# A mixture-of-experts transformer layer: the router's steps, the expert work and the table of tiles put at other places between the attention steps

## The chip, the cores and the metric

The kernel runs on one core of one Trainium2 chip. The metric is the device time of one execution in microseconds, as the median of the runs. Before the change it is 2489.47 us (median of 3 runs, 2486.24 to 2494.16 us).

## The reference

Sixteen sequences ("batches" below) of 512 tokens with 256 values each go through one adaptive layer-norm transformer block. `mod` is computed once from a small conditioning input.

```python
h = _layernorm(x) * (1 + ca) + sa
qkv = h @ w_qkv                       # 16 heads of 16 values
Q, K = apply_rope(Q), apply_rope(K)
attn = softmax(where(causal, (Q K^T) * 16**-0.5, -1e6))
x = x + ga * ((attn @ V) @ w_proj + b_proj)
h = _layernorm(x) * (1 + cb) + sb
scores = sigmoid(h @ router_weight.T) # 16 experts in 4 groups
# best 2 groups by the sum of their two best experts, then the best 4 experts in them
w = scores[chosen] / sum * 2.5
y = sum over the 4 chosen e of w[e] * ((silu(h @ w_gate[e].T) * (h @ w_up[e].T)) @ w_down[e].T)
x = x + gb * y
```

## The kernel before

**Order of the work.** Every engine has its own list of instructions, written out by hand, and semaphores tie the lists together. For each batch `b` there is `attention(b)` and then `tail(b)`. Attention runs over eight pairs of heads. A pair has six score steps, `step(h, k)`, three for each head. One step (`fill_both`, L556) computes scores twice: a transposed block for the exponential (into `ps_t`, L577), and, for the pair two ahead, a block `ps_s` (L583) with a mask added by a bf16 product (L587), from which VectorE takes row maxima (`row_max`, L1219 and L1216). Six of those and two short instructions (`maxima`, L1233 and L1235) give the pair's maxima. TensorE turns them (`max_rows`, L550) right after a later pair's first step, and VectorE adds them into `QT` (`maxima_in`, L1242). The two banks of `ps_s` alternate, so a score step waits for the row maximum two fills back. Every second pair has the products with V (`values`, L608).

**Tail.** The tail turns and projects the attention's output (L801 to L819), normalises, computes the router's logits (`logits`, L835), and prepares the next batch: QKV, rope, stacks, and the fills of `ps_s` for its pairs 0 and 1 (`fill_s`). VectorE puts the router's 28 steps (`route`) between the tail's row maxima; step 25 reads the ranks that TensorE computes in `rank` (L690, L694). `place_tokens` then tells GpSimd where each token goes, and `scatter` sends it there by indirect DMAs (L1775).

**Experts.** Tokens are sorted by expert in DRAM, in four parts of four batches. Once a part is complete, VectorE computes a table of tiles (`tile_table`, `table_out`, `rows_table`), TensorE turns it (`table_rows`, L703), and SyncE fills the pads with zeros (`fill_pads`, L445, 16 DMAs whose address is read into a register first). Each part then has 40 "duos" of two 128-token tiles. A duo is a slot of four pieces on TensorE: piece 0 is the transposes of the duo before (L644) and half of gate and up (four products, L635), piece 1 the other half, piece 2 the transposes of the next duo's tokens (L620), piece 3 the down product of the duo before (L653). ScalarE has `a_out`, `tanh`, `x_out`, `y_out`, VectorE has `gate` and `up` (L1250, L1257), and SyncE has `store_rows` (L430) and `load_rows` for the duo three on (L420), which waits until the duo one on has been turned.

**Where the slots lie.** `plan()` spreads the first three parts' 120 duos over the attention pairs and the tails of batches 4 to 15. The last part's 40 duos run bare, after batch 15. The results are gathered (`gather`, L1791), weighed (`weigh`) and added (`add_stream`) one batch per batch from batch 8 on; of the eight batches left over, four (16 tiles) are combined beside the last 40 duos and four after them.

**Which batch holds how many slots.** By `plan()`, batches 0 to 3 have none. Batch 4 has 3 in attention and 3 in the tail. Batches 5 to 7 and 9 to 11 have 8 and 2 (tail places 1 and 4), batch 8 has 7 and 3, batch 12 has 7 and 4, and batches 13 to 15 have 8 and 3 (places 1, 4, 7).

Of the kernel before, what the change touches and what calls it, by code (L numbers as in the profile page):

```python
# [39 lines left out]
ROUTER_STEPS = 28  # L40

# [27 lines left out]
TAIL_PLACES = (4, 1)  # L69
MORE_PLACES = (7, 3)  # L70
BEGIN_PAIR = 4
END_PAIR = 3
SECOND_IN_PAIR = (7, 6)


def plan():

    pair_slots, tail_slot, combines = {}, {}, {}
    for k in range(1, len(PARTS)):
        first, end, last = PART_FIRST[k], PART_FIRST[k] + PARTS[k], k + 1 == len(PARTS)  # L80
        pairs = [(b, p) for b in range(first, end) for p in range(PAIRS) if b > first or p > BEGIN_PAIR]
# [3 lines left out]
        wanted += [(b, PAIRS, u) for u in TAIL_PLACES for b in range(first, end)]  # L85
        wanted += [(b, PAIRS, u) for u in MORE_PLACES for b in range(first, end)]
        wanted += [(b, p, 1) for p in SECOND_IN_PAIR for b in range(first, end)]
        q = FIRST_DUO[k - 1]
        for b, p, u in sorted(wanted[:DUOS[k - 1]]):
# [5 lines left out]
        assert q == FIRST_DUO[k]  # L95
    pending = list(range(BATCH))
    for b in range(PART_FIRST[2], BATCH):
        if PART_OF[pending[0]] <= PART_OF[b] - 2:
            combines[b] = pending.pop(0)
# [50 lines left out]
def build(nc, x, wqkv, wproj, bproj, rw, rbias, wex, ct, wmod, cosq, sinq, tril_bias, ident, zeros, iota, tile_no, region,  # L150
# [5 lines left out]
    with ExitStack() as ctx:  # L156
# [22 lines left out]
        mask_h = sb("mask_h", [P, 2 * P], BF16)  # L179
# [59 lines left out]
        yg = sb("yg", [P, 2, TOP_K, DIM])  # L239
# [106 lines left out]
        gathered = signals("gathered", 16 * TOP_K)  # L346
# [21 lines left out]
        def gathers_done(eng, batches):  # L368
            for i in range(2):
                eng.wait_ge(gathered[i].sem, gathered[i].at(batches * TILES // 2, 0))  # L370
# [6 lines left out]
        def _(sp):  # L377
# [97 lines left out]
            def batch(b):  # L475
# [16 lines left out]
                for p in range(PAIRS):  # L492
                    if first and p == 1:
                        fill_pads(k - 1)
                    if first and p == BEGIN_PAIR:
                        if k >= 2:
                            store_rows(FIRST_DUO[k - 1] - 1)
                        part_begin(k - 1)
                    if b in COMBINE and p in (4, 5):
                        load_residual(COMBINE[b], p - 4)  # L500
                    for q in PAIR_SLOTS.get((b, p), []):
                        slot(q)
                    if b in COMBINE and p >= 6:
                        store_out(COMBINE[b], p - 6)
                        load_residual(COMBINE[b], p - 4)
                for u in range(TAIL_SLOTS):
                    if (b, u) in TAIL_SLOT:
                        slot(TAIL_SLOT[b, u])
                    if b in COMBINE and u in (2, 4):
                        store_out(COMBINE[b], 1 + u // 2)  # L510
# [1412 lines left out]
```

## Time and profile before

| what | value |
|---|---|
| median of 3 runs | 2489.47 us |
| profiled execution, its own time | 2493.37 us |
| its span, first to last instruction | 2491.3 us |
| mean granted TensorE clock | 0.852 |
| PE (matmul) busy | 2095.4 us (84%) |
| PEld (weight load) busy | 1314.0 us (53%) |
| DVE (VectorE) busy | 1443.7 us (58%) |
| ACT (ScalarE) busy | 996.8 us (40%) |
| POOL (GpSimd) busy | 887.1 us (36%) |

The profile is of one execution. The ends of matmuls are modelled, so in the sequence of matmuls the distance from start to start is the sound number. A share of busy time over the whole span says little here, since attention, tails, bare duos and the last gathers have different limits. The mean clock of 0.852 is a mix of stretches at 2.4 GHz (1.0) and at 1.2 GHz (0.5).

### The profile page before, as it was taken

How to read it: one execution, taken by the hardware profiler on the slowest of the kernel's cores; microseconds unless marked ns; L12 is line 12 of the kernel's file. 1: busy time of each engine (PE TensorE's matmuls, PEld its weight loads, DVE VectorE, ACT ScalarE, POOL GpSimd, SP SyncE). 2: the span in 40 equal slices, each digit the busy share in tenths (PEclk: the TensorE clock that was granted, in tenths of full speed). 3: DMA queues.
4: the chain of work that ended last, by engine and by line, in shares of the span. 5: the costliest groups of instructions: out<-in, count | busy, mean ns of one | idle time of the engine just before them, and what ended most of it. 6: DMA issues, size and time to landing. Idle time of an engine off the chain costs nothing. (4 is left out here: it accounts for less than half of the span.)

```text
span 2491.3 us, 37895 instructions
## 1 busy us (share of the span) xinstructions
PE 2095.4 (84%) x11408; PEld 1314.0 (53%) x11408; DVE 1443.7 (58%) x3602; ACT 996.8 (40%) x2036; POOL 887.1 (36%) x1242
## 2 busy tenths in 40 slices
PE   6988888888899999988898999988998989648840
PEld 4454545454656555555555565554656565436520
DVE  3555556566564646466666656576666666524445
ACT  2333343423445444434344454444454544314420
POOL 1114141414141313225253443535262534343346
PEclk8676767677989898978999898989899999869975
DMA  5010101112131213124233223334232424256655
GB/s 188 1 39 30 39 31 38 38 33 79 42 113 50 95 43 98 56 68 129 77 117 98 93 72 113 91 98 123 79 115 73 130 64 130 72 161 196 189 154 142
DMA packets 172241, 223.89 MB, mean 90 GB/s; under 512 B 21872, under 2 KB 151552, under 8 KB 170512
## 3 DMA queue, kind: packets, MB, share of 16 engines
q1 hardware_dynamic: 147472, 154.33, 19.8%
q0 software_dynamic: 24576, 67.14, 8.7%
q8 instruction: 102, 1.67, 0.3%
q14 instruction: 91, 0.75, 0.1%
HBM read 129.03 MB, written 100.75 MB: 92 GB/s over the span
## 5 line engine op out<-in xcount | busy, mean ns | idle before, releaser
L974 ACT ACTIVATE probs<-ps_t 128x512 f32<-128x512 f32 (+1 forms) x768 | 399.2, 526 | 657.7 <-PE ps_t L577 650.1
L583 PE MATMUL ps_s<-KT,QT 64*128 64x256 f32 (+2 forms) x1024 | 450.1, 483 | 39.9 <-DVE mmax L1219 17.1
L577 PE MATMUL ps_t<-QT,KT 64*128 64x256 f32 (+2 forms) x1024 | 404.3, 444 | 58.6 <-DVE mmax L1219 45.6
L1219 DVE TENSOR_REDUCE mmax<-ps_s 128x1 f32<-128x512 f32 (+1 forms) x512 | 316.4, 620 | 223.3 <-PE ps_s L587 209.4
L1775 POOL DMA_INDIRECT sorted_x<-h_tok,place_u x256 | 253.8, 991 | 362.3 <-DVE place_u L1522 297.8
L635 PE MATMUL ps_m<-w_exp,hT 128*128 x1280 | 354.0, 410 | 12.4 <-issue 10.2
L1752 POOL TENSOR_SCALAR_AFFINE_SELECT probs<-probs 128x384 f32<-128x384 f32 x256 | 135.3, 529 | 546.9 <-ACT probs L974 546.2
L1791 POOL DMA_INDIRECT yg<-sorted_y,row_y x256 | 250.8, 980 | 200.8 <-DVE xc L1281 105.9
L577 PEld LDWEIGHTS ps_t<-QT,KT 64*128 64x128 f32 x1024 | 190.5, 210 | 247.6 <-issue 196.3
L635 PEld LDWEIGHTS ps_m<-w_exp,hT 128*128 128x128 f32 x1280 | 231.2, 200 | 67.5 <-issue 43.9
L583 PEld LDWEIGHTS ps_s<-KT,QT 64*128 64x128 f32 x1024 | 209.3, 227 | 81.7 <-DVE mmax L1219 35.6
L1216 DVE TENSOR_REDUCE mmax<-ps_s 128x2 f32<-128x512 f32 x256 | 176.8, 691 | 98.0 <-PE ps_s L587 94.2
L587 PE MATMUL ps_s<-mask_h,idn_h 128*128 128x128 bf16 (+1 forms) x1024 | 232.1, 272 | 0.0
L1760 POOL TENSOR_TENSOR work<-work 128x512 f32<-128x512 f32 x64 | 87.3, 1363 | 332.5 <-DVE work L1385 332.3
L608 PE MATMUL ps_o<-probs,V 128*17 128x512 f32 (+3 forms) x2048 | 177.7, 473 | 11.3 <-POOL probs L1755 11.3
L1250 DVE SCALAR_TENSOR_TENSOR gt<-gt,ps_m 128x256 f32<-128x256 f32 x160 | 66.4, 415 | 207.3 <-ACT gt L988 207.1
L587 PEld LDWEIGHTS ps_s<-mask_h,idn_h 128*128 128x128 bf16 x1024 | 81.7, 101 | 198.6 <-issue 196.0
L653 PE MATMUL ps_y<-w_exp,aT 128*128 x640 | 183.1, 411 | 2.2 <-ACT aT L964 2.2
L790 PE MATMUL ps_t<-idn,OT 128*128 128x128 f32 x1024 | 157.4, 305 | 29.4 <-ACT QT L964 13.3
L790 PEld LDWEIGHTS ps_t<-idn,OT 128*128 128x128 f32 x1024 | 130.7, 157 | 50.0 <-issue 32.1
L620 PE MATMUL ps_m<-idn,xs 128*128 128x128 f32 x640 | 104.2, 287 | 39.2 <-issue 28.1
L988 ACT ACTIVATE gt<-ps_m 128x256 f32<-128x256 f32 x160 | 61.5, 385 | 183.0 <-PE ps_m L635 183.0
(175 smaller groups left out, 2981.5 us busy)
## 6 DMA issues: line engine op xcount, KB each, us to landing
xs<-sorted_x SPq DMA_DIRECT2D x320, 128.0 KB
sorted_y<-ye SPq DMA_DIRECT2D x160, 256.0 KB
x_in<-x SPq DMA_DIRECT2D x16, 512.0 KB, 4.4
x<-x SPq DMA_DIRECT2D x16, 512.0 KB, 3.9
x_dram<-x SPq DMA_DIRECT2D x16, 512.0 KB, 5.3
sorted_x<-zeros SPq DMA_DIRECT2D x64, 128.0 KB
xc<-x_dram SPq DMA_DIRECT2D x64, 128.0 KB
y<-xc SPq DMA_DIRECT2D x64, 128.0 KB, 2.6
```

The source lines that it names most:

```text
L577: t_last = mm(t_bank[:, at:at + SEQ - q0], KT[t_rows, t_pair, kt * P:(kt + 1) * P], QT[t_rows, t_pair, q0:SEQ], start=True, stop=True)
L583: mm(s_bank[:, at:at + n], QT[s_rows, p, qt * P:(qt + 1) * P], KT[s_rows, p, 0:n], start=True, stop=False, skip_group_check=True)
L587: ins = mm(s_bank[:, lo:hi], idn_h[:], mask_h[:, 0:n], start=False, stop=True, skip_group_check=True)
L608: ins = mm(ps_o[r0:r0 + HD + 1, kt * P:SEQ], V[:, kt, h, :], probs[:, h % PROB_BUFS, KT_AT[kt]:KT_AT[kt] + n], start=kt == 0, stop=kt == T ...
L635: ins = mm(ps_m[q % 2][:, j * GATE_UP:(j + 1) * GATE_UP], hT[:, q % 2, KC * j + c, :], w_exp[:, bass.ds(offsets[q, j] + c * GATE_UP, GATE_ ...
L653: ins = mm(ps_y[:, j * DIM:(j + 1) * DIM], aT[:, q % 2, j, :], w_exp[:, bass.ds(offsets[q, j] + KC * GATE_UP, DIM)], start=True, stop=True)
L790: ins = nc.tensor.transpose(bank[:, j * P:(j + 1) * P], src[:, 2 * p:2 * p + 2, :].rearrange("p h r -> p (h r)"), idn[:])
L974: nc.scalar.activation(probs[:, h % PROB_BUFS, at:at + n], ps_t[:, f % 2, 0:n], ACT.Exp, scale=SCALE)\
L1216: ins = nc.vector.tensor_reduce(mmax[:, h, 0:2], ps_s[:, f % 2, :].rearrange("p (t n) -> p t n", t=2), AX_X, ALU.max)
L1219: ins = nc.vector.tensor_reduce(mmax[:, h, qt:qt + 1], ps_s[:, f % 2, 0:(qt + 1) * P], AX_X, ALU.max)
L1775: po.indirect_dma_start(out=sorted_x[k % 2][:, :], out_offset=bass.IndirectOffsetOnAxis(ap=place_u[:, t, j:j + 1], axis=0), in_=h2_tok[:, ...
L1791: po.indirect_dma_start(out=yg[:, n % 2, j, :], out_offset=None, in_=sorted_y[k % 2][:, :], in_offset=bass.IndirectOffsetOnAxis(ap=row_y[: ...
```

## The change

- **Slots in attention, two pieces.** Pieces 0 and 1 both come behind the second score step, pieces 2 and 3 both behind the fifth. `max_rows` now follows the first step directly. ScalarE's and VectorE's own order within a slot stays.
- **Router.** Steps 0 to 15 stay in the tail. Steps 16 to 25 go to VectorE's pairs 0 and 1 of the next batch's attention, and 26 and 27 with `place_tokens` to pair 2. `rank` goes to pair 1. The scatters go from heads 0 to 7 to heads 6 to 13.
- **Table.** In a part's first batch the table goes from the tail before to pairs 2 and 3, `table_rows` to the end of pair 3, `rows_table` to pair 6, `fill_pads` to pair 5, and the part's first slot from attention's pair 5 to tail place 4. The part before ends in pair 6.
- **Tail slots.** They take places 4 and 7, and place 1 only where more are needed. The pieces of the slot at place 7 are laid between the next batch's score fills.
- **Kept duos.** Ten duos of the third part are kept and run after batch 15's tail, while the router, scatter, pads and table of the last part are made. SyncE issues the pads between the fifth and the sixth of them.
- **Combining** starts one batch later (batch 9), so nine batches are left at the end, of which five (20 tiles) go beside the last 40 duos. `yg` has four buffers for two.
- **Mask.** For one kind of fill the keys are laid in reverse block order, so one mask product of 384 columns takes the place of two of 256 and 128.

By `plan()` batch 4 then has 2 slots, both in the tail; batches 5 and 9 have 8 + 3; 6, 7, 10, 11 and 13 have 8 + 2 (places 4 and 7); 8 and 12 have 7 + 2; 14 and 15 have 8 + 1 (place 4).

```diff
+ROUTER_PARTS = (((16,), (17,), (18,), (19,)),
+                ((20,), (21, 22), (23, 24), (25,)),
+                ((26,), (27,), (), ()))
-TAIL_PLACES = (4, 1)
-MORE_PLACES = (7, 3)
-BEGIN_PAIR = 4
-END_PAIR = 3
-SECOND_IN_PAIR = (7, 6)
+TAIL_PLACES = (4, 7)
+MORE_PLACES = (1, 3, 5, 6)
+BEGIN_PLACE = 4
+END_PAIR = 6
+RANK_PAIR = 1
+TABLE_PAIR = 3
+YG_BUFS = 4
+KEPT = 10
+GATHERS = {0: (0, 1, 2), 1: (3, 4, 5), 2: (6, 7, 8), 3: (9, 10, 11), 4: (12, 13), 5: (14, 15)}
+SCATTERS = {h: (2 * h - 12, 2 * h - 11) for h in range(6, 14)}
...
     # SyncE, after the last batch
             store_x1(LAST)
-            fill_pads(len(PARTS) - 1)
+            for i in range(KEPT):
+                if i == KEPT // 2:
+                    fill_pads(len(PARTS) - 1)
+                slot(FIRST_DUO[-1] - KEPT + i)
+            store_rows(FIRST_DUO[-1] - 1)
             part_begin(len(PARTS) - 1)
...
     # TensorE, one fill
-                        mm(s_bank[:, at:at + n], QT[s_rows, p, qt * P:(qt + 1) * P], KT[s_rows, p, 0:n],
+                        keys = KT[s_rows, p, 0:n]
+                        if qt == 1:
+                            keys = keys.rearrange("p (b n) -> p b n", b=2)[:, ::-1, :]
+                        mm(s_bank[:, at:at + n], QT[s_rows, p, qt * P:(qt + 1) * P], keys,
...
     # TensorE, attention
                     step(h0, 0)
-                    if slots:
-                        slot_piece(slots[0], 0)
                     if p + 1 < PAIRS:
                         max_rows(b, p + 1)
                     step(h0, 1)
                     if slots:
-                        slot_piece(slots[0], 1)
+                        slot_a(slots[0])
                     step(h0, 2)
...
                     step(h1, 0)
+                    if p == RANK_PAIR and b:
+                        rank(b - 1)
...
-                    elif slots:
-                        slot_piece(slots[0], 2)
                     step(h1, 1)
                     elif slots:
-                        slot_piece(slots[0], 3)
+                        slot_b(slots[0])
                     step(h1, 2)
-                    if p == 0 and b and PART_OF[b] != PART_OF[b - 1]:
+                    if p == TABLE_PAIR and b and PART_OF[b] != PART_OF[b - 1]:
+                        pe.wait_ge(ot_ready.sem, ot_ready.at(b, 1))
                         table_rows(PART_OF[b - 1])
...
     # TensorE, tail: fills of the next batch
+                for i in range(4):
+                    if more:
+                        fill_s(n, 0, 1 + i)
+                    if late is not None:
+                        slot_piece(late, i)
...
-                rank(b)
...
     # TensorE, after the last batch
+            for i in range(KEPT):
+                if i == 2:
+                    rank(LAST)
+                slot_a(FIRST_DUO[-1] - KEPT + i)
+                slot_b(FIRST_DUO[-1] - KEPT + i)
+            part_end(len(PARTS) - 2)
+            pe.wait_ge(placed.sem, placed.at(LAST, 1))
             table_rows(len(PARTS) - 1)
             part_begin(len(PARTS) - 1)
...
     # VectorE, attention (router_part(i) calls route(b - 1, *ROUTER_PARTS[p][i]))
                     if p + 1 < PAIRS:
                         maxima_in(b, p + 1)
+                    router_part(0)
                     if ahead:
                         row_max(b, p + 2, 1)
                         row_max(b, p + 2, 2)
                     if slots:
                         gate(slots[0])
+                    router_part(1)
                     if ahead:
                         row_max(b, p + 2, 3)
                     if slots:
                         up(slots[0])
+                    router_part(2)
                     if ahead:
                         row_max(b, p + 2, 4)
                         row_max(b, p + 2, 5)
                         maxima(b, p + 2)
+                    router_part(3)
+                    if p == 2 and b:
+                        place_tokens(b - 1)
+                    if first and p in (2, 3):
+                        tile_table(PART_OF[b - 1], p - 2)
...
     # VectorE, after the last batch
+            route(LAST, 16, 17, 18)
+            kept(0, 1)
+            route(LAST, *range(19, 25))
+            kept(2)
+            route(LAST, 25, 26, 27)
+            place_tokens(LAST)
+            kept(3)
+            tile_table(len(PARTS) - 1, 0)
+            tile_table(len(PARTS) - 1, 1)
+            kept(*range(4, KEPT))
             table_out(len(PARTS) - 1)
```

## Rows read from the trace of the kernel before

**Rows 1.** Windows, attentions of batches 2, 4, 6, 8, 12: length, busy us (instructions) per engine, PEclk, DMA.

```profile
310.90:381.20 70.30, 62.36 (x332) 28.83 (x332) 35.32 (x74) 28.00 (x55) 28.20 (x48) 0.70 0.10 35
...
556.70:637.10 80.40, 69.75 (x388) 35.32 (x388) 44.78 (x105) 32.65 (x66) 29.07 (x48) 0.76 0.24 76
...
827.60:909.30 81.70, 78.88 (x478) 46.62 (x477) 41.96 (x90) 41.32 (x87) 28.18 (x48) 0.92 0.23 75
1098.90:1190.60 91.70, 82.12 (x463) 46.95 (x463) 54.72 (x125) 39.94 (x83) 47.88 (x68) 0.84 0.38 116
...
1653.10:1739.50 86.40, 76.52 (x462) 43.93 (x462) 54.76 (x125) 39.57 (x83) 47.81 (x68) 0.92 0.40 122
```

**Rows 2.** Window of batch 6's tail.

```profile
909.30:963.90 54.60, 47.74 (x234) 34.48 (x235) 36.31 (x108) 20.08 (x41) 7.83 (x9) 0.84 0.20 63
```

**Rows 3.** Timeline, TensorE, a pair with a slot: start us, us, instruction, [idle before].

```profile
854.75 0.49 PE L577 MATMUL ps_t<-QT,KT 64*128 64x512 f32 x1
...
855.25 0.39 PE L644 MATMUL ps_m<-idn,gt 128*128 128x128 f32 x2
...
856.34 0.60 PE L550 MATMUL ps_s<-idn,mt 128*128 128x128 f32 x4
...
862.50 0.50 PE L577 MATMUL ps_t<-QT,KT 64*128 64x512 f32 x1
```

**Rows 4.** Timeline, VectorE, in the same pair.

```profile
855.95 0.20 DVE L1235 SCALAR_TENSOR_TENSOR mt<-mmax,mt 128x8 fp32r<-128x8 f32 x1
856.08 0.68 DVE L1219 TENSOR_REDUCE mmax<-ps_s 128x1 f32<-128x512 f32 x1
```

**Rows 5.** Timeline, TensorE, a pair without a slot, clock at 1.0.

```profile
336.08 0.47 PE L577 MATMUL ps_t<-QT,KT 64*128 64x512 f32 x1 [0.34 <-ACT probs L974]
...
337.05 0.63 PE L550 MATMUL ps_s<-idn,mt 128*128 128x128 f32 x4 [0.31 <-DVE mt L1235]
...
341.61 0.46 PE L577 MATMUL ps_t<-QT,KT 64*128 64x512 f32 x1 [0.15 <-DVE mmax L1216]
```

**Rows 6.** Timeline, VectorE, after batch 15: router step 16, `place_tokens`, table steps 1 and 11.

```profile
2176.89 0.17 DVE L1484 CAST expert_of<-i 128x16 f32<-128x16 uint32 x1
...
2181.83 0.17 DVE L1522 CAST place_u<-place 128x16 uint32<-128x16 f32 x1
...
2181.99 0.16 DVE L1542 TENSOR_TENSOR T<-counts,region 128x16 f32<-128x16 f32 x1
...
2185.21 0.16 DVE L1560 TENSOR_TENSOR table_f<-tiny 128x1 f32<-128x1 f32 x1
```

**Rows 7.** Timeline, TensorE: first fill in batch 6's tail, first step of batch 7.

```profile
947.76 0.49 PE L583 MATMUL ps_s<-KT,QT 64*128 64x512 f32 x1 [0.69 <-ACT KT L964]
...
963.91 0.76 PE L577 MATMUL ps_t<-QT,KT 64*128 64x512 f32 x1
```

**Rows 8.** Windows: batch 7's pair 0, then pair 5 of batches 6 and 14.

```profile
963.90:973.10 9.20, 9.19 (x46) 6.06 (x46) 5.47 (x11) 4.35 (x9) 2.32 (x4) 0.81 0.04 15
872.80:885.40 12.60, 10.61 (x48) 6.30 (x47) 7.56 (x20) 5.21 (x12) 2.58 (x5) 0.73 0.14 43
1978.10:1987.90 9.80, 7.81 (x48) 4.90 (x47) 7.45 (x20) 4.73 (x11) 6.05 (x9) 1.00 0.32 97
```

**Rows 9.** After batch 15's attention: its window, TensorE's first bare duo, SyncE's pads and loads.

```profile
2143.10:2214.50 71.40, 26.93 (x134) 20.83 (x134) 31.95 (x111) 8.78 (x18) 26.65 (x27) 0.70 0.34 104
...
2214.56 1.09 PE L620 MATMUL ps_m<-idn,xs 128*128 128x128 f32 x4 [28.13 <-issue]
...
2185.51 21.26 SPq L445 DMA_DIRECT2D sorted_x<-zeros  x16
2210.32 3.72 SPq L420 DMA_DIRECT2D xs<-sorted_x  x4
```

**Rows 10.** Windows: the 40 bare duos, and what follows them.

```profile
2214.50:2395.30 180.80, 154.33 (x720) 110.95 (x720) 74.21 (x175) 74.58 (x159) 53.09 (x56) 0.98 0.60 180
2395.30:2491.30 96.00, 0.00 (x0) 0.00 (x0) 44.65 (x98) 0.60 (x1) 65.52 (x64) 0.51 0.51 142
```

More of the change, by code:

```diff
@@ L80, in plan @@
         first, end, last = PART_FIRST[k], PART_FIRST[k] + PARTS[k], k + 1 == len(PARTS)
-        pairs = [(b, p) for b in range(first, end) for p in range(PAIRS) if b > first or p > BEGIN_PAIR]
+        pairs = [(b, p) for b in range(first + 1, end) for p in range(PAIRS)]
         if not last:
@@ L84, in plan @@
         wanted = [(b, p, 0) for b, p in pairs]
-        wanted += [(b, PAIRS, u) for u in TAIL_PLACES for b in range(first, end)]
-        wanted += [(b, PAIRS, u) for u in MORE_PLACES for b in range(first, end)]
-        wanted += [(b, p, 1) for p in SECOND_IN_PAIR for b in range(first, end)]
+        for u in TAIL_PLACES + MORE_PLACES:
+            wanted += [(b, PAIRS, u) for b in range(first, end) if b > first or u >= BEGIN_PLACE]
         q = FIRST_DUO[k - 1]
-        for b, p, u in sorted(wanted[:DUOS[k - 1]]):
+        for b, p, u in sorted(wanted[:DUOS[k - 1] - (KEPT if last else 0)]):
             if p == PAIRS:
@@ L368, in gathers_done @@
         def gathers_done(eng, batches):
-            for i in range(2):
-                eng.wait_ge(gathered[i].sem, gathered[i].at(batches * TILES // 2, 0))
+            for i in range(YG_BUFS):
+                eng.wait_ge(gathered[i].sem, gathered[i].at(batches * TILES // YG_BUFS, 0))
         def left_tile(s):
@@ L1199, in _ @@
                 tail(b)
+            for q in range(FIRST_DUO[-1] - KEPT, FIRST_DUO[-1]):
+                slot_a(q)
+                slot_b(q)
+            part_end(len(PARTS) - 2)
             part_begin(len(PARTS) - 1)
@@ L1361, in attention @@
                             nc.vector.tensor_copy(modA[:], mods[:, b + 1, :]).then_inc(mod_a.sem, 1)
+                    if first and p == 6:
+                        rows_table(PART_OF[b - 1])
+                    if b in COMBINE and p >= 6:
+                        weigh(COMBINE[b], 2 * p - 12)
+                        weigh(COMBINE[b], 2 * p - 11)
             def o_token(b, t):
@@ L1727, in _, with kept @@
                 tail(b)
+            def kept(*numbers):
+                for i in numbers:
+                    gate(FIRST_DUO[-1] - KEPT + i)
+                    up(FIRST_DUO[-1] - KEPT + i)
+            route(LAST, 16, 17, 18)
[8 more added lines that the diff above has]
+            kept(*range(4, KEPT))
             table_out(len(PARTS) - 1)
```

175 lines of the change are left out of this document (77 added, 98 removed).

## The prediction

> **What bounds the kernel now.** I read the windows of the attentions and tails first, then the timeline of one pair on TensorE and VectorE, then the stretch after batch 15. An attention with slots is TensorE's: busy 78.88 of 81.70 us, with VectorE at half of that; one without slots still takes 70.30 us at a clock of 0.70 [rows 1]. So a slot costs little where it fills waits and raises the clock. In a slot pair the reader should look at what covers what. The pair runs 862.50 - 854.75 = 7.75 us. The first slot piece stands between the first score step and `max_rows`, and takes 856.34 - 855.25 = 1.09 us [rows 3]. VectorE ends the maxima that `max_rows` needs at 855.95 + 0.20 = 856.15 [rows 4], so the piece fills just the time in which TensorE would have to wait. A tail is a chain of engines that wait for one another, TensorE busy 47.74 of 54.60 us [rows 2]; its last 963.91 - 947.76 = 16.15 us are fills, row maxima and router steps [rows 7]. After batch 15 TensorE sits idle 28.13 us, behind SyncE's pads (21.26 us) and then the loads [rows 9]. The bare duos are TensorE's again; the last 96.0 us are GpSimd's 64 gathers [rows 10].
>
> **The hole at `max_rows` (+58 us).** With two pieces, `max_rows` stands behind the first step at once and can start no earlier than about 856.2, 0.14 us before now. The 1.09 us piece then comes behind the second step instead. 0.95 us are lost in each such pair. Gathering the pieces saves perhaps 0.2 us of changes between product shapes, an estimate of mine. I take 0.75 us. The upper bound comes from a pair without a slot, in which `max_rows` already follows the first step: 341.61 - 336.08 = 5.53 us, with 0.31 us idle before it [rows 5]. The slot's products are 0.22 + 3 x 0.87 + 0.44 = 3.27 us (from the 1.09 us piece, two transposes and four products). Together that is 8.80 us, 1.05 more than now. The lower bound is that 0.31 us. Afterwards 86 pairs have slots, 9 of them in pair 7, which has no `max_rows`: 77 x 0.75 = +58 (from +23 to +81).
>
> The Trainium skill, "TensorE: Matmul & The Clock Gate", section "Step-by-step: what each phase is for", says that only weight loads are pulled ahead and matmuls keep program order. By that nothing behind `max_rows` fills the hole, and the sum would take 77 x 0.95 = +73 here; if products could pass, it would take nothing.
>
> **Router steps in attention (+31).** Steps 16 to 27 and the place cast take 2181.83 + 0.17 - 2176.89 = 5.1 us on VectorE, of which 0.85 is a slot's gate and up: 4.2 us per batch, fifteen times [rows 6]. Behind them on VectorE stand row maxima, and TensorE's next fills wait for these, the banks being two. Steps 17 to 25 lie in pairs 0 and 1, about 2.9 us; the pair has some 1.7 us of VectorE time to spare, but in its middle, not at row maximum 4 or behind the maxima. I take 2.3 us exposed in the 11 batches with slots and 1.5 in batches 1 to 4: 25 + 6. Bounds: nothing, and 15 x 4.2 = 63.
>
> **Tails (-65).** The fill stretch loses those steps and the ranks. VectorE is left with 12 row maxima of about 0.64 us, 0.7 for `maxima_in`, 0.8 of maxima, 1.25 of steps 14 and 15 and 0.85 of gate and up, 11.3 us; with 1.5 us of waits 12.8, against 16.15 [rows 7]. Ten tails (4 to 13): -33. The slot pieces between the fills lie in TensorE's waits there. The four tails without slots give 2.5 us each, batch 14's 1: -11. Nine tails lose the slot at place 1, which nothing covers (0.22 + 8 x 0.217 = 2.0 us by [rows 3]), and batch 12 the one at place 3: -21. Bounds -30 and -85.
>
> **Clock behind the tail (-12).** Batch 7's pair 0 takes 9.20 us at 0.81 [rows 8]. With slot work between the fills I expect 1.0 and about 7.9 us (before the losses above) in nine batches: -12, from -15 to 0.
>
> **Table (-4).** Table steps take 3.4 us of VectorE [rows 6]. They now delay pair 3's row maxima by 2.3 us, and `table_rows` makes TensorE wait about 3.4 us at the end of pair 3; each costs all, since no slot stands behind it: 5.7 us. Batches 8 and 12 also end a part in pair 6 (+1.3), lack pair 7's slot (-2.5), and I allow 3 us of low clock. From batch 6's 81.70 this makes 89.2 for each, against 91.70 and 86.40; batch 4 gets 70.3 + 5.7 = 76.0 against 80.40 [rows 1]. Sum: -2.5 + 2.8 - 4.4. Bounds -15 and +10. `rows_table` (three passes, 4.2 us) goes to pair 6, which has no row maxima: nothing. SyncE's 21.26 us of pads go to pair 5 and later, where only one store waits behind them.
>
> **The end (+27).** From batch 15's logits (2169) ten kept duos start. The router and the first four duos take turns on VectorE, so place tokens comes near 2186, and TensorE ends the fifth duo near 2192. SyncE then issues 21.26 us of pads from 2196 to 2217, and behind them stands the load for the ninth duo. TensorE runs the sixth, seventh and half of the eighth (to 2204) and waits until 2222 [rows 9]. Two and a half duos, the last downs, the turned table, then loads that take 2214.56 - 2210.32 = 4.2 us: first bare duo near 2242, for 2214.56. The scatter (16 indirect DMAs, GpSimd) ends near 2209 and is covered. Bounds +10 (pads cost half) and +35 (low clock).
>
> **Bare duos (+3).** Four more tiles are combined beside them. TensorE is not busy 26.5 us there, with 16 tiles [rows 10]; at most 1.7 us per tile, I take 0.8. Bounds 0 and 7.
>
> **At nothing.** The mask saves 256 products, but as many columns: 0 (down to -10). Four gather buffers: the last 64 gathers are issued one behind the other in 85 of those 96.0 us [rows 10], so GpSimd hides it: 0. Gathers at heads 0 to 5 and scatters at 6 to 13 are as many as before; GpSimd is busy 28 to 48 us of each attention [rows 1]. Uncovered, each gather would cost its 1.3 us.
>
> **Sum.** 58 + 31 - 65 - 12 - 4 + 27 + 3 = +38 us. Span 2491.3 + 38 = 2529; that execution took 2493.37 us in all, so 2531. Against the median, 3.9 us lower, 2489.47 + 38 = 2527.
>
> **Rivals.**
> *VectorE takes it all in its idle time (faster).* It is busy only 41.96 of 81.70 us [rows 1]. Then the hole is 0.3 us and the router free: 23 + 0 - 65 - 12 - 4 + 27 + 3 = -28, 10 more from the mask: 2451. Against it: 856.15 is the end of a chain that starts with the last fill, and its idle time lies elsewhere. It decides for faster once hole and router together cost less than 51 us. Chance 0.15.
> *The kept duos do their work (no change).* The pads land without holding the ninth load, and the end costs 5; the router costs 18: 58 + 18 - 65 - 12 - 4 + 5 + 3 = +3, 2492. Against it: SyncE has one list, and its loads stand behind the pads. Chance 0.10.
> *The clock falls (slower still).* Pair 5 takes 12.60 us at 0.73 and 9.80 at 1.00 [rows 8]. With a hole in each pair TensorE is busy about 91%, between the 89% of attentions at 0.70 and the 97% at 0.92 [rows 1]. If a third of the 86 pairs fall, 29 x 2.8 = +81: 2608. The Trainium skill, "TensorE: Matmul & The Clock Gate", section "Loop structure matters more than you think", says that waits between matmuls let the clock drop and back-to-back products keep it; that speaks against this change, and by it 2608 would be the time. Against: full-clock pairs without slots, with 1.2 us idle of 5.53, exist [rows 5]. Chance 0.15.
>
> **Numbers.** The forecast has 0.60; its own range is 2500 to 2565. Below 0.3% (7.5 us) a measurement of this kernel can't tell a difference. Faster: 0.15 and 0.02 of the second rival, 0.17. Same: 0.06 of it and 0.02 of the forecast, 0.08. Slower: 0.75. Range 2482 to 2580: it takes in the second rival and the lighter part of the third.
>
> **What would show it.** Hole: about 1 us idle before `max_rows` in slot pairs, released by VectorE's maxima, and pairs of 8.5 us for 7.75; wrong if 7.8. Router: pairs 0 and 1 near 9.5 us. Tail: the fill stretch near 12.8 us. Clock: 1.0 in pair 0. End: a wait of some 18 us in the eighth kept duo for a load, and the first bare duo about 98 us behind batch 15's attention, for 71.4. The prediction falls if the slot pairs keep their time or the wait at the end is missing.

## The result and the profile after

The changed kernel takes 2565.98 us (median of six runs, 2560.24 to 2571.37) against 2491.81 of the kernel before in the same series (six runs, 2484.79 to 2497.14). The ratio is 1.0296, with a 95% interval of 1.0276 to 1.0315: slower by 74 us. Forecast were 2527 us and 38 us, with a range up to 2565 for the main case and to 2580 in all. The profiled execution has a span of 2569.6 us, 78 more than before. The sign and the places of the losses were as forecast. The size of one was not.

The span splits as follows. "Attention" is from a batch's first score product to its first output transpose, "tail" from there to the next batch's first score product.

| part of the span | before, us | after, us | difference | forecast |
|---|---|---|---|---|
| setup | 65.8 | 63.5 | -2 | 0 |
| 16 attentions | 1266.4 | 1380.7 | +114 | +73 |
| 15 tails | 810.9 | 749.1 | -62 | -65 |
| batch 15's attention to first bare duo | 71.4 | 101.6 | +30 | +27 |
| bare duos and last gathers | 276.8 | 274.7 | -2 | +3 |

Windows of the kernel after, with the columns of [rows 1]: the attentions of batches 2, 4 and 6, batch 6's tail, the attentions of batches 8 and 12, then the stretch from batch 15's attention to the first bare duo.

```profile
312.90:389.40 76.50, 68.02 (x330) 32.29 (x330) 39.08 (x88) 28.03 (x55) 30.49 (x50) 0.65 0.10 35
565.80:646.70 80.90, 69.46 (x335) 33.20 (x336) 46.56 (x113) 28.10 (x55) 32.34 (x50) 0.63 0.20 59
836.80:927.40 90.60, 81.83 (x475) 50.15 (x476) 44.10 (x104) 40.51 (x87) 30.97 (x50) 0.91 0.28 91
927.40:976.90 49.50, 43.38 (x222) 30.53 (x222) 32.78 (x95) 20.32 (x41) 5.82 (x7) 0.93 0.10 27
1116.40:1213.80 97.40, 82.79 (x462) 50.46 (x462) 50.70 (x127) 39.21 (x84) 31.43 (x50) 0.86 0.28 89
1686.40:1783.40 97.00, 82.60 (x462) 49.99 (x462) 57.89 (x143) 39.24 (x84) 42.40 (x62) 0.86 0.35 108
2193.30:2294.90 101.60, 61.36 (x279) 46.53 (x280) 37.14 (x123) 24.07 (x50) 34.86 (x38) 0.81 0.41 129
```

Set batch 6 beside its line in [rows 1]. The attention is 8.9 us longer. TensorE's busy time rose by 2.95 us (78.88 to 81.83) with 3 matmul records fewer, and its idle time by 5.95 us (2.82 to 8.77). Two things therefore went wrong, not one. Batch 2 has no slot and is 6.2 us longer; nearly all of that is busy time, at 0.65 for 0.70. The tail is 5.1 us shorter [rows 2].

The hole, in pair 3 of batch 6 in the kernel after (TensorE, columns of [rows 3]):

```profile
870.17 0.49 PE L588 MATMUL ps_t<-QT,KT 64*128 64x512 f32 x1
...
871.60 0.63 PE L561 MATMUL ps_s<-idn,mt 128*128 128x128 f32 x4 [0.77 <-DVE mt L1252]
...
872.90 0.38 PE L658 MATMUL ps_m<-idn,gt 128*128 128x128 f32 x2
873.12 2.04 PE L649 MATMUL ps_m<-w_exp,hT 128*128 x8
...
878.99 0.49 PE L588 MATMUL ps_t<-QT,KT 64*128 64x512 f32 x1
```

Between the first step and `max_rows` TensorE is idle for 0.77 us and VectorE's maxima release it. The slot's work stands behind both and can't fill that time. The pair takes 878.99 - 870.17 = 8.82 us, for 7.75 in [rows 3]. Over the whole kernel the idle time in front of `max_rows` is one line of the view of groups, here of the kernel after and then of the kernel before:

```profile
L561 PE MATMUL ps_s<-idn,mt 128*128 128x128 f32 x512 | 99.1, 327 | 68.2 <-DVE mt L1252 65.6
```

```profile
L550 PE MATMUL ps_s<-idn,mt 128*128 128x128 f32 x512 | 99.4, 329 | 10.4 <-DVE mt L1235 9.6
```

That is 57.8 us of new idle time. Some 7 us of it stand in the tails (6.9 us for 0.2 before), and they are there without the hole too, so the hole's own share is about 51. That the forecast's price was also 58 is chance: it was 0.95 us a pair less a gain, and the idle time is 0.08 us in pair 0, 0.51 in pair 1 and 0.76 to 0.93 in pairs 2 to 6. Most of the rest of the loss is not idle time. Pairs 0 and 1 of batch 7 in the kernel after:

```profile
976.80:987.90 11.10, 10.78 (x46) 7.01 (x46) 6.38 (x15) 4.24 (x10) 1.04 (x2) 0.70 0.52 171
987.90:999.20 11.30, 10.37 (x56) 7.28 (x56) 6.57 (x17) 4.46 (x11) 1.80 (x4) 0.85 0.15 46
```

Pair 0 took 9.20 us at 0.81 in [rows 8]. I forecast 1.0 for it and 9.5 us; it has 0.70 and 11.10 us.

### The profile page after: what moved, and what is told of

Same layout as the page of the kernel before. It is cut to its first block and busy times, and to the rows that moved or that the text cites. A ratio compares the mean times of both kernels' runs of the same rounds, so it can differ in the third digit from the quotient of the medians.

```text
span 2569.6 us, 37520 instructions
## 1 busy us (share of the span) xinstructions
PE 2132.9 (83%) x11152; PEld 1341.9 (52%) x11152; DVE 1421.9 (55%) x3610; ACT 990.3 (39%) x2037; POOL 882.8 (34%) x1234
## 5 line engine op out<-in xcount | busy, mean ns | idle before, releaser
L597 PE MATMUL ps_s<-KT,QT 64*128 64x256 f32 (+2 forms) x1024 | 432.2, 465 | 13.4 <-ACT KT L978 11.1
L649 PE MATMUL ps_m<-w_exp,hT 128*128 x1280 | 384.7, 449 | 18.3 <-issue 14.5
L1824 POOL DMA_INDIRECT yg<-sorted_y,row_y x256 | 250.4, 978 | 187.8 <-issue 65.8
L649 PEld LDWEIGHTS ps_m<-w_exp,hT 128*128 128x128 f32 x1280 | 267.8, 227 | 86.8 <-issue 49.4
L597 PEld LDWEIGHTS ps_s<-KT,QT 64*128 64x128 f32 x1024 | 200.9, 218 | 56.4 <-ACT KT L978 16.9
L601 PEld LDWEIGHTS ps_s<-mask_h,idn_h 128*128 128x128 bf16 x768 | 75.5, 98 | 187.8 <-issue 183.0
L667 PE MATMUL ps_y<-w_exp,aT 128*128 x640 | 167.4, 384 | 2.4 <-ACT aT L978 2.4
L561 PE MATMUL ps_s<-idn,mt 128*128 128x128 f32 x512 | 99.1, 327 | 68.2 <-DVE mt L1252 65.6
```

What stands on the lines that cost most here:

```text
L597: mm(s_bank[:, at:at + n], QT[s_rows, p, qt * P:(qt + 1) * P], keys, start=True, stop=False, skip_group_check=True)
L601: ins = mm(s_bank[:, lo:hi], idn_h[:], mask_h[:, 0:n], start=False, stop=True, skip_group_check=True)
L649: ins = mm(ps_m[q % 2][:, j * GATE_UP:(j + 1) * GATE_UP], hT[:, q % 2, KC * j + c, :], w_exp[:, bass.ds(offsets[q, j] + c * GATE_UP, GATE_ ...
L667: ins = mm(ps_y[:, j * DIM:(j + 1) * DIM], aT[:, q % 2, j, :], w_exp[:, bass.ds(offsets[q, j] + KC * GATE_UP, DIM)], start=True, stop=True)
L1824: po.indirect_dma_start(out=yg[:, n % YG_BUFS, j, :], out_offset=None, in_=sorted_y[k % 2][:, :], in_offset=bass.IndirectOffsetOnAxis(ap=r ...
```

## The experiments

Twelve kernels ran in three series, each beside its own runs of the kernel before. Ratios are to these. "The line of `max_rows`" is the line of groups shown above. "Slot batches" are the eight batches 5 to 7, 9 to 11, 13 and 14, which have slots and no table; a time of a pair in them is the mean over the eight, in one profiled execution.

### Two pieces alone, in the kernel before (b_two)

```diff
                     step(h0, 0)
-                    if slots:
-                        slot_piece(slots[0], 0)
                     if p + 1 < PAIRS:
                         max_rows(b, p + 1)
                     step(h0, 1)
                     if slots:
-                        slot_piece(slots[0], 1)
+                        slot_a(slots[0])
...
-                    elif slots:
-                        slot_piece(slots[0], 2)
                     step(h1, 1)
...
                     elif slots:
-                        slot_piece(slots[0], 3)
+                        slot_b(slots[0])
```

> The kernel before with attention's slots in two pieces, that alone. Hole theory: about +0.95 us in each pair with a slot and max_rows, some 80 pairs, so +65 to +80 us, near 2562. Router theory: at most +20, near 2510.

Measured: 2557.73 us, ratio 1.0235 (1.0216 to 1.0254), +58 us over 2499.79. Its line of `max_rows`:

```profile
L550 PE MATMUL ps_s<-idn,mt 128*128 128x128 f32 x512 | 101.1, 332 | 58.5 <-DVE mt L1231 56.5
```

That is 48 us more idle than before, and pairs 1 to 4 of the slot batches are longer by 0.90, 0.55, 0.99 and 0.62 us. So this part of the change alone makes the kernel slower, by the amount that I had forecast for it. It leaves open why the changed kernel loses more.

### Four pieces again, in the changed kernel (a_four)

The reverse of the diff above.

> The changed kernel with attention's slots in four pieces again; nothing else undone. Hole theory (TensorE waits for VectorE's maxima at max_rows because piece 0 no longer covers that time, about 0.95 us in each of 77 pairs, and the clock falls now and then behind it): 65 to 80 us less than the changed kernel, near 2495 us. Router theory (row maxima pushed back by the router steps in pairs 0 and 1 are the main loss): at most 20 us less, near 2550.

Measured: 2475.56 us, ratio 0.9908 (0.9883 to 0.9933), further down than the 65 to 80 us expected. All the rest of the change together is therefore a gain, of 0.9%. The merge costs 1.0296 - 0.9908 = 3.9%, or 97 us here, against 58 us in the kernel before. Windows of this kernel: batch 6's attention, then its pairs 0 and 1.

```profile
816.90:898.60 81.70, 78.48 (x474) 46.51 (x474) 45.32 (x104) 41.24 (x87) 30.60 (x50) 0.94 0.31 101
816.90:826.40 9.50, 9.28 (x44) 5.88 (x44) 6.26 (x15) 4.65 (x10) 1.04 (x2) 0.82 0.59 199
826.40:835.20 8.80, 8.76 (x54) 6.04 (x54) 6.62 (x17) 4.39 (x10) 1.53 (x4) 1.00 0.22 61
```

The same matmuls with the same router steps beside them take 81.83 us of TensorE's time in two pieces and 78.48 in four. Idle are 8.77 and 3.22. Of the 8.9 us that this batch gains, 5.55 are idle time and 3.35 busy time, with a granted clock of 0.94 for 0.91. The forecast without its hole term, 2527 - 58 = 2469, is met here: 0.9908 x 2489.47 = 2467.

### The first of the two pieces ahead of `max_rows` (a_first), and piece 0 behind it (b_maxfirst)

```diff
--- a_first, against the kernel after
                     step(h0, 0)
+                    if slots:
+                        slot_a(slots[0])
                     if p + 1 < PAIRS:
                         max_rows(b, p + 1)
                     step(h0, 1)
-                    if slots:
-                        slot_a(slots[0])
--- b_maxfirst, against the kernel before
                     step(h0, 0)
-                    if slots:
-                        slot_piece(slots[0], 0)
                     if p + 1 < PAIRS:
                         max_rows(b, p + 1)
+                    if slots:
+                        slot_piece(slots[0], 0)
```

> The changed kernel with the first of the two pieces put ahead of max_rows instead of behind the second step; the pieces stay two. If the hole is what costs, this recovers it as four pieces do, 65 to 80 us less than the changed kernel (near 2495), and perhaps some us more, the products lying together. If it is the gathering of the pieces in itself that costs (row maxima, exponentials and tanh pushed back), it stays within 15 us of the changed kernel, 2550 or more.

> The kernel before with piece 0 moved behind max_rows, still ahead of the second step; four pieces as before. Hole theory: the wait at max_rows is open as in the changed kernel, but only until the maxima are there, and the piece then fills the wait for the next row maximum (0.6 us): some +25 to +50 us, near 2530. Gathering theory: nothing, within 5 us of the kernel before.

Measured: a_first 2469.14 us, ratio 0.9891 (0.9867 to 0.9914); b_maxfirst 2551.86 us, ratio 1.0229 (1.0205 to 1.0253). The piece count is not the cause. With two pieces and something ahead of `max_rows` the kernel is 1.1% faster than before; with four pieces and nothing ahead of it, 2.3% slower (+52 us, just over the +25 to +50 expected). The start of a pair in a_first:

```profile
838.53 0.49 PE L588 MATMUL ps_t<-QT,KT 64*128 64x512 f32 x1
...
839.24 1.89 PE L649 MATMUL ps_m<-w_exp,hT 128*128 x8
840.97 0.60 PE L561 MATMUL ps_s<-idn,mt 128*128 128x128 f32 x4
```

`max_rows` has no idle time in front of it, and the line for the whole kernel falls from 68.2 to 17.4 us.

### The router steps back in the tail (a_router), and the same without the hole (a_first_router)

```diff
-ROUTER_PARTS = (((16,), (17,), (18,), (19,)),
-                ((20,), (21, 22), (23, 24), (25,)),
-                ((26,), (27,), (), ()))
+ROUTER_PARTS = ()
...
-                    if p == RANK_PAIR and b:
-                        rank(b - 1)
...
+                if more:
+                    rank(b)
...
                 route(b, 15)
                 if more:
+                    route(b, 16, 17, 18)
                     row_max(n, 0, 3)
...
+                    route(b, 19, 20, 21, 22, 23, 24)
...
+                    route(b, 25, 26, 27)
+                    place_tokens(b)
```

> The changed kernel with router steps 16 to 27, the rank product and the place tokens back in the tail, where before had them; the expert work of a pair stays in two pieces. Theory A (the router steps make pairs 0 and 1 late, and together with the hole at max_rows they let the clock fall): pairs 0 and 1 of slot batches go from 11.0 and 11.3 us to about 10 and 9.3, attention loses 30 to 45 us over the kernel; the stretch of fills in the tail takes the steps back, 15 tails by 3 us, +45: 2565 to 2580 in all. Theory B (the router in attention costs nothing, all the loss is the hole): attention keeps its 90 us, the tails grow: 2566 + 45 = 2610. Theory C (the router is the larger half of the loss): attention falls by 70 us or more, 2540 or less.

> The same as the last, and the first of the two pieces stands ahead of max_rows, so that no hole is there either. If the hole and the router add up, it stands to the changed kernel with only the first piece moved (2469) as the last one stands to the changed kernel (2566). If they reinforce each other (both make the same row maxima late), the router is worth less here: attention loses only 10 to 25 us against 2469's 80 us a batch, the tails gain 45, so 2490 to 2505, slower than 2469.

Measured: a_router 2570.69 us, ratio 1.0305 (1.027 to 1.034), as slow as the changed kernel's 1.0296. a_first_router 2489.01 us, ratio 0.997 (0.9948 to 0.9991), against 0.9891 for a_first. Sums from the traces, in us:

| | hole, router in attention | hole, router in tail | no hole, router in attention | no hole, router in tail |
|---|---|---|---|---|
| 16 attentions | 1380.7 | 1316.6 | 1259.4 | 1232.1 |
| 15 tails | 749.1 | 808.2 | 763.1 | 815.3 |

Moving the router steps takes 59 us (52 without the hole) out of the tails. In attention they cost 27 us where there is no hole, and 64 where there is one. The forecast was 31. These are sums of four single executions. By the medians the move is worth 0.8% (20 us, give or take 8) without the hole and nothing with it (2 us, give or take 10). So the two costs that I added reinforce each other, but by some 17 us of the whole, give or take 13, and not by the full 37.

What the router steps cost in attention is not the wait that I forecast. TensorE's idle time in the sixteen attentions grows by 5 us without the hole (92.8 to 97.9) and by 1 with it (152.4 to 153.3). The rest is busy time, and 21.6 us of it are work that the forecast left out: the products of `rank`, which came to pair 1 with the steps. In batch 2 of the kernel after, at a granted clock of 0.5:

```profile
325.62 0.66 PE L704 MATMUL ps_o<-member,below_t 128*128 128x80 f32 x2
326.07 1.81 PE L708 MATMUL ps_o<-member,ones_t 128*128 128x64 f32 x8
327.81 0.58 PE L588 MATMUL ps_t<-QT,KT 64*128 64x256 f32 x1
```

From the start of `rank` to the next product are 2.19 us here and in batches 1, 3 and 4, and 1.17 us in the eleven others, where `rank` runs at 1.0.

### Where they meet (a_early4)

```diff
                     step(h0, 0)
+                    if slots and p <= RANK_PAIR:
+                        slot_piece(slots[0], 0)
                     if p + 1 < PAIRS:
                         max_rows(b, p + 1)
                     step(h0, 1)
-                    if slots:
+                    if slots and p <= RANK_PAIR:
+                        slot_piece(slots[0], 1)
+                    elif slots:
                         slot_a(slots[0])
...
```

The pieces 2 and 3 likewise, so that pairs 0 and 1 have four pieces and the others two.

> The changed kernel with the expert slots of pairs 0 and 1 in four pieces again, the other pairs as changed (two pieces, behind the second and the fifth step). Theory A (what the forecast missed is that the hole and the router steps meet in pairs 0 and 1 at a lower clock): these two pairs go from 11.0 and 10.4 us to 9.6 and 8.8, about -3.0 us in each of 11 batches, 2566 - 33 = 2533; pairs 2 to 6 keep their hole of 0.76 us. Theory B (each pair loses the same, wherever it lies): 2 of 7 holes go, 22 x 0.76 = 17 us, 2549.

Measured: 2516.28 us, ratio 1.011 (1.0079 to 1.0141), 46 us less than the changed kernel by the ratios (its profiled execution, with a span of 2500.7, is the fastest of its five). 22 holes of 0.76 us would be 17 us; the ones that pairs 0 and 1 really have, 0.59 us together, make 6 to 7. Its batch 6:

```profile
820.70:905.20 84.50, 76.58 (x474) 46.31 (x474) 44.49 (x104) 40.85 (x87) 30.78 (x50) 0.96 0.29 94
```

Against the changed kernel's 90.60, idle time is down by 0.85 us (8.77 to 7.92) and busy time by 5.25 us, with five holes still there. In its slot batches pair 0 takes 9.63 us and pair 1 8.78, as in a_four (9.61 and 8.75), for 11.02 and 10.42. The loss beyond the idle time thus hangs on the two pieces of pairs 0 and 1, as theory A says, and it is larger than it said (33 us): pair 6 also came down, from 11.35 to 10.11, which it had not foreseen.

The reason that theory A gives, that router steps and hole meet, holds for one of the two pairs at most. Pair 1 takes 10.81 us in a_first, which has no hole, and 7.94 in a_first_router, which has neither hole nor router steps there; with the hole and without the steps (a_router) it takes 8.78. What is dear in pair 1 is two pieces beside router steps and `rank`, wherever the first piece stands. Pair 0 has a loss from the place (11.02 us for 9.88 in a_first), though it has next to no idle time in front of `max_rows`; its clock is 0.70 for 0.81. Why the clock falls there is not shown.

### The pads in four groups (a_pads)

```diff
+PADS_AT = {i + 5: range(4 * i, 4 * i + 4) for i in range(4)}
...
-                if i == KEPT // 2:
-                    fill_pads(len(PARTS) - 1)
+                if i in PADS_AT:
+                    fill_pads(len(PARTS) - 1, PADS_AT[i])
```

with experts 0 to 3 ahead of the sixth kept duo's slot in SyncE's list, 4 to 7 ahead of the seventh's, and so on.

> The changed kernel with SyncE's 16 pads at the end issued in four groups of four, behind kept duos 5, 6, 7 and 8, in place of all behind the fifth. Theory A (SyncE issues pads and loads from one list, and 21.3 us of pads hold up the ninth load): the wait of 18.9 us in the eighth kept duo shrinks to 0 to 3 us, and the end, 101.6 us, becomes 83 to 87: 2566 - 16 = 2550. Theory B (the wait is for the load's own transfer, or for a buffer, and not for its place in the list): the wait stays, 2566.

Measured: 2560.6 us, ratio 1.0247 (1.0216 to 1.0277). The end takes 92.3 us for 101.6. What it looked like in the kernel after, on TensorE and then on SyncE:

```profile
2276.76 1.12 PE L634 MATMUL ps_m<-idn,xs 128*128 128x128 f32 x4 [18.89 <-DMA xs<-sorted_x]
...
2294.86 1.08 PE L634 MATMUL ps_m<-idn,xs 128*128 128x128 f32 x4 [4.58 <-issue]
...
2250.40 20.37 SPq L453 DMA_DIRECT2D sorted_x<-zeros  x16
2270.83 0.57 SPq L438 DMA_DIRECT2D sorted_y<-ye  x1
2272.20 1.90 SPq L428 DMA_DIRECT2D xs<-sorted_x  x2
```

SyncE issues 16 pads for 20.37 us, then a store, then the load that TensorE waits for; the load goes out at 2272.20 and TensorE goes on at 2276.76. With the pads split:

```profile
2256.62 0.66 PE L636 MATMUL ps_m<-idn,xs 128*128 128x128 f32 x4 [1.77 <-DMA xs<-sorted_x]
...
2266.02 1.11 PE L636 MATMUL ps_m<-idn,xs 128*128 128x128 f32 x4 [5.93 <-DMA xs<-sorted_x]
...
2283.16 1.09 PE L636 MATMUL ps_m<-idn,xs 128*128 128x128 f32 x4 [8.06 <-issue]
```

The place in the list was the cause (theory A), but only half of the 18.89 us comes back. Two shorter waits of 7.7 us together remain, and the last wait, before the first bare duo, grows from 4.58 to 8.06 us. In SyncE's list the last four pads now come just ahead of the last stores and that load, which is the likely reason.

### The tail's places alone, in the kernel before (b_places)

```diff
-TAIL_PLACES = (4, 1)
-MORE_PLACES = (7, 3)
+TAIL_PLACES = (4, 7)
+MORE_PLACES = (1, 3)
```

> The kernel before with the tail's duos at places 4 and 7 in all batches and at 1 and 3 in some, in place of 4 and 1 in all and 7 and 3 in some. Forecast by the changed kernel's tails: nine tails lose a slot at place 1 that nothing covers (2.0 us each) and gain one at place 7, which here stands at its old spot ahead of the fills. If place 1 is the dear one: -10 to -20 us, 2470 to 2480. If a slot costs its TensorE time wherever it stands in a tail, and the changed kernel's gain comes from the pieces between the fills: no change, 2490.

Measured: 2474.0 us, ratio 0.9923 (0.99 to 0.9946), 19 us faster. The tails give 10 of them (810.9 to 801.2) and the attentions 9, mostly in pair 5 (12.28 to 11.58), whose order nobody touched. Place 1 was dearer than place 7; how much of the 19 us it is by itself, and how much the clock, stays open.

### Two pieces with the first ahead, in the kernel before (b_first)

```diff
                     step(h0, 0)
-                    if slots:
-                        slot_piece(slots[0], 0)
+                    if slots:
+                        slot_a(slots[0])
                     if p + 1 < PAIRS:
                         max_rows(b, p + 1)
                     step(h0, 1)
-                    if slots:
-                        slot_piece(slots[0], 1)
...
```

The second piece, `slot_b`, stands behind the fifth step.

> The kernel before with two pieces, the first ahead of max_rows, the second behind the fifth step. Theory A (the grouping itself costs nothing or helps, and only the place behind the second step is dear): pairs as in the changed kernel with the first piece ahead, pair 5 near 8.9 us in place of 12.3: 2490 - 20 = 2470, not slower than before. Theory B (two pieces are worse than four in this kernel, since the first now also delays max_rows by 0.9 us): 2500 or more.

Measured: 2470.21 us, ratio 0.9898 (0.9877 to 0.9919). Two pieces are better than four also here, by 1.0%, if the first of them stands ahead of `max_rows`. Pair 1 is longer than in the kernel before, by 0.26 us (7.80 to 8.06): `max_rows` comes later. Pair 5 goes from 12.28 to 9.50 us and gives more than the others lose.

With this run the place of the first piece can be priced apart from the grouping. Putting it behind the second step and not ahead of `max_rows` costs 3.4% in the kernel before (b_first to b_two), 3.4% in the changed kernel with the router steps in the tail (a_first_router to a_router) and 4.1% in the changed kernel (a_first to the kernel after): 84, 84 and 101 us, give or take 7 to 10. The grouping, with the first piece kept ahead, gains 25 us in the kernel before and 4 in the changed one (a_four to a_first), the second not clear of noise. So the +58 of b_two is 84 - 25 within a rounding, and the 97 in the changed kernel is 101 - 4. Of the 39 us between them some 17 come from the place, and with the router steps back in the tail they are gone; some 21 come from the grouping's gain, which the changed kernel does not have. Neither share is known to better than 10 us or so.

TensorE's time in the sixteen attentions of one execution each, in us:

| kernel | in all | busy | idle |
|---|---|---|---|
| before | 1266.4 | 1170.7 | 95.7 |
| b_two | 1328.4 | 1172.7 | 155.7 |
| a_four | 1286.6 | 1192.1 | 94.5 |
| after | 1380.7 | 1227.5 | 153.3 |

The merge adds the same idle time in both kernels, 60 and 59 us. It adds 2 us of busy time in the one and 35 in the other, for the same products. By the granted clocks TensorE spends 73 us more of these attentions at 1.2 GHz in the kernel after than in a_four (455 for 382), and 14 more in b_two than in the kernel before (359 for 345). Of the 35 us, 13 lie in batches 0 to 3, which have no slot, so the edit does not touch them.

### The combinations (c_first_pads and c_mix_pads)

c_first_pads is a_first with the pads of a_pads. c_mix_pads has the four pieces in pairs 0 and 1, the first of two ahead of `max_rows` in the others, and the pads in groups of 2, 3, 3, 4 and 4 from the fifth kept duo's slot on:

```diff
                     step(h0, 0)
+                    if slots and p <= RANK_PAIR:
+                        slot_piece(slots[0], 0)
+                    elif slots:
+                        slot_a(slots[0])
                     if p + 1 < PAIRS:
                         max_rows(b, p + 1)
                     step(h0, 1)
-                    if slots:
-                        slot_a(slots[0])
+                    if slots and p <= RANK_PAIR:
+                        slot_piece(slots[0], 1)
...
```

> The changed kernel with the first of the two pieces ahead of max_rows, and the 16 pads in four groups of four behind kept duos 5 to 8. Each alone gave -97 us and, with 9 us less at the end by its trace, -12. They lie in different stretches, so they should add: 2469 - 9 = 2460, ratio to the kernel before 0.985. If the pads at the end of the run with only the pads moved were gained by chance, 2469.

> As the last, but four pieces in pairs 0 and 1 (where the router steps are), and the pads from the fourth kept duo on in groups of 2, 3, 3, 4 and 4. In the trace with the first piece ahead, pair 1 took 10.8 us in slot batches against 8.75 with four pieces: -2 us in 10 batches, and 3 to 5 us less at the end: 2460 - 24 = 2436. If the clock fall of pair 1 only moves to another pair (with four pieces everywhere pair 5 took 12.2 us, with two 8.9), it gives back all of the 20: 2456.

Measured: c_first_pads 2455.42 us, ratio 0.9845 (0.9822 to 0.9868); c_mix_pads 2447.7 us, ratio 0.9804 (0.9781 to 0.9826), beside 2494.36 of the kernel before. The first adds up as forecast. The second is the fastest of all, 2.0% faster than the kernel before and 4.8% than the changed one, though the 2436 us expected of it were not reached. Its batch 6:

```profile
824.20:901.90 77.70, 74.78 (x475) 45.98 (x475) 44.40 (x104) 39.77 (x87) 30.65 (x50) 0.97 0.30 97
```

Against c_first_pads it gained 8 us by the medians (10 by the ratios, give or take 8) where I expected 24, 20 of them of pair 1. Pair 1 did fall (10.84 to 8.76 us in the slot batches), but pair 5 rose from 8.91 to 9.31 us, and the tails from 754.5 to 759.4.

## Why the prediction failed, step by step

**The hole at `max_rows` (+58): the step that failed.** The mechanism was right: nothing behind `max_rows` fills the hole, as a_first and b_maxfirst show. The order rule of the Trainium skill, "TensorE: Matmul & The Clock Gate", section "Step-by-step: what each phase is for", fits: the slot's products stood behind the waiting `max_rows`, and none passed it in 0.77 us. What failed is the price of 0.75 us in each of 77 pairs. It was worked out from rows at a granted clock of 1.0, in which nothing else was moved, and the fall of the clock behind such holes went into a rival and stood at nothing in the sum. In the kernel before the price comes out (+58), as the balance of two larger effects (84 and -25, where I had 73 and -15). In the changed kernel the same edit costs 97 us: 59 us of idle time, as in the kernel before, and 35 us of TensorE's busy time at a lower clock, for 2. This one term is the whole miss: without it the forecast is 2469, and a_four has 2467, the errors of the other terms, told below, cancelling each other. Why the clock falls more often there is shown only so far that it hangs on the two pieces in pairs 0 and 1 and on the router steps beside them; its cause stays open.

**Router steps in attention (+31): the number was near, the mechanism was not.** Measured are 27 us without the hole, 64 with it. I priced VectorE's steps, as waits of TensorE for row maxima, and gave the moved products of `rank` nothing. The waits are 5 us (1 with the hole) and `rank` takes 21.6 us, so the agreement at 27 is luck. Pairs 0 and 1 were forecast near 9.5 us; pair 1 takes 9.5 to 9.6 in five batches (10 to 14) and 11.2 to 11.4 in five others (5 to 9); in three of the first five, pair 2 takes 12.8 to 13.2 us instead of 11.1.

**Clock behind the tail (-12): did not come.** The slot pieces between the fills were to bring pair 0 to 1.0. In the slot batches it takes 9.23 us before, 9.61 in a_four and 11.02 in the kernel after, and in none of the twelve kernels is its granted clock above 0.87 in any batch. The mechanism of the third rival (the clock falls, 2608 us, given 0.15) was thus partly at work, but not spread over a third of the pairs: it sat mostly in pairs 0, 1 and 6 and in the attentions without slots. The Trainium skill, same page, section "Loop structure matters more than you think", says that long waits between matmuls let the clock drop. The traces agree in direction (batch 6 at 0.94 with four pieces and 0.91 with the hole), but the waits here are below 1 us, and in batch 6 the holes of pairs 2 to 4 cost no clock: all three run at 1.00.

**Attentions without slots: a loss that I had not priced.** Batches 0 to 3 are 23 us longer, of which the router steps were to be 4.5 (in batches 1 to 3). Pair 1 of batches 1 to 3 costs 2.0 us each, at 0.5, which is `rank`. Another 13 us are in pair 7. The same 57 matmuls of batch 0 in the kernel after, in a_four and in the kernel before:

```profile
122.50:136.80 14.30, 12.84 (x57) 6.82 (x57) 1.29 (x2) 5.08 (x11) 3.56 (x7) 0.64 0.12 38
```

```profile
124.00:135.70 11.70, 9.95 (x57) 5.08 (x58) 1.29 (x2) 5.08 (x11) 3.57 (x7) 0.85 0.14 47
```

```profile
124.00:134.30 10.30, 8.42 (x57) 4.48 (x57) 1.29 (x2) 5.08 (x11) 3.58 (x7) 1.00 0.18 53
```

No edit changes this pair's order, and b_first, which doesn't touch these batches at all, has 14.26 us there. What decides when the clock falls in it stays open. Some 13 of the 41 us that attention lost beyond the forecast are of this kind. They are partly this one execution: it was the slowest of the six, 5 us above their median, and a_pads, which is the same kernel up to batch 15's attention, takes 49.4 us in these four pairs for 56.9 (44.0 before). Its sixteen attentions together take 1378.1 us for 1380.7, so the total stands.

**Tails (-65): right in sum, not in its parts**, -62. The fill stretch of batch 6 in the kernel after, its first fill and then batch 7's first step, is 976.79 - 963.47 = 13.3 us, for 16.15 in [rows 7] and 12.8 forecast:

```profile
963.47 0.50 PE L597 MATMUL ps_s<-KT,QT 64*128 64x512 f32 x1 [0.69 <-ACT KT L978]
...
976.79 0.76 PE L588 MATMUL ps_t<-QT,KT 64*128 64x512 f32 x1
```

a_router gives back 59 of the 62 us: the gain hangs on the router steps being gone. I had 44 us for them and 21 for the slots that leave places 1 and 3, of which 3 are left here. That place 1 is dear in the kernel before (10 us of tails in b_places) does not carry over; that the sum came out is partly luck.

**Table (-4): too low.** Batches 4, 8 and 12 gained 16.8 us. Their share of the other terms was about +14 (twice 7 x 0.75 + 2.3 - 1.3, and 1.5 in batch 4) and of this one -4, so they missed by 7. Pair 3 of batch 8 takes 16.29 us in the kernel after, 7.5 more than batch 6's, for 5.7 forecast, at 0.84; the two pairs behind it run at 0.80 and 0.74. The clock is the likely reason, but no run tries it.

**The end (+27): right**, +30, with the wait of 18.89 us in the eighth kept duo for a forecast of some 18, and the first bare duo 101.6 us behind the attention for 98.

**Bare duos (+3) and the things at nothing: near.** From the first bare duo on:

```profile
2294.90:2569.60 274.70, 153.91 (x720) 110.00 (x720) 128.59 (x296) 75.04 (x160) 126.42 (x128) 0.82 0.59 176
```

That is 2 us less than before [rows 10], and below the bound of 0 that I gave. But the same stretch takes 277.5 us in a_first, 280.7 in a_pads and 281.6 in a_four, where nothing in it was edited, so single executions differ here by more than the term. Four gather buffers bring no clear gain. The mask's share was not measured by itself.

## What to carry to other kernels

Before work is grouped into fewer, larger pieces, look for what each small piece covers: here 1.09 us of expert products stood exactly over VectorE's chain of maxima, and one piece kept ahead of the waiting instruction turns a loss of 3% into a gain of 1%. The idle time of an edit carries over from one kernel to another (60 and 59 us here); what the clock makes of it does not (2 and 35 us), so try such an edit inside the change that it belongs to. When one engine's steps move, list the work of the other engines that moves with them: here `rank`, 21.6 us. A burst of transfers in one engine's list (16 pads, 20 us) is priced by the load behind it; split it, and look then for the next wait, which takes part of the gain back.

## What the runs showed of the hardware

- A granted clock can fall with little idle time about it: pair 0 of batch 7 is busy 10.78 of 11.10 us and runs at 0.70, and what went before it, the fill stretch, was busy as well (12.63 of 13.40 us, at 0.87). Pair 3 of batch 6, with 0.77 us idle in 8.8, runs at 1.00. Idle share of a pair does not tell its clock.
- A low clock moves when the order changes elsewhere. Pair 5 takes 12.28 us in the kernel before, 12.43 in the changed one, 9.86 in b_maxfirst, 9.50 in b_first and 8.91 in a_first, with the same work in it. Differences of 2 to 3 us in one pair are thus no evidence for the edit in that pair; only sums over batches are.
- SyncE needs 1.1 to 1.3 us for the issue of each pad, whose address comes from a register (20.37 us for 16 in one go, 4.39 for 4), and 0.4 to 1.0 us for a store or a load at a fixed place (0.38 and 0.57 for a store, 1.43 and 1.90 for two loads).
- Small products are not cheap. The ten matmul records of `rank` (fp32, 16 to 80 columns) take 1.17 us at a granted clock of 1.0, 0.12 us each, as much as a transpose of 128 columns (four in 0.44 us), and 2.19 us at 0.5.
